# Final norm of a mixture-of-experts layer: all row tiles loaded during the seventh expert, the last two experts' rows put over the output

**Profiler page.** The page is one execution under the profiler, slowest core; times in us unless marked ns, Lnnn a source line. Parts: engine busy times, 40 slices in busy tenths (PEclk is TensorE's granted clock), DMA queues, the critical chain, the costliest instruction groups (busy, mean ns, idle before and its releaser), DMA issues.

```text
span 1090.2 us, 21113 instructions; the slowest of 8 cores (1081.2 to 1090.2 us)
## 1 busy us (share of the span) xinstructions
PE 978.6 (90%) x6505; PEld 521.5 (48%) x6505; DVE 508.1 (47%) x1233; ACT 520.7 (48%) x875; POOL 311.0 (29%) x429
## 2 busy tenths in 40 slices
PE   3999999999999999989825989999999999999990
PEld 1455565656655555545413444444444444444440
DVE  3566677677777767677653542121212020102452
ACT  2566676767776767678815413121222222131352
POOL 1123434444544442222101032131303130321144
PEclk9999999999999999999955999999999999999995
DMA  9995899979999998437799969999898989894993
GB/s 250 169 95 60 101 127 105 120 83 93 117 114 115 103 109 96 146 112 237 257 293 271 221 129 212 192 231 182 205 199 195 210 177 224 177 269 108 293 370 156
DMA packets 41691, 188.66 MB, mean 173 GB/s; under 512 B 5359, under 2 KB 5359, under 8 KB 32240
## 3 DMA queue, kind: packets, MB, share of 16 engines
q0 software_dynamic: 24880, 105.68, 63.5%
q1 hardware_dynamic: 16704, 81.62, 23.2%
HBM read 223.73 MB, written 71.30 MB: 271 GB/s over the span
## 4 chain that ended last, share of the span: by engine, by line
PE 77%; issue 6%; DVE 5%; DMA 5%; ACT 3%; POOL 2%; SPq 1%; DVEq 0%; another core or an unknown queue 0%; POOLq 0%; ACTq 0%
PE ps L1511 18%; PE ps L1537 16%; PE ps L524 14%; PE ps L569 5%; PE ps L1034 4%; PE ps L601 3%; PE ps L794 2%; PE ps L804 2%; DMA AR<-accd 2%; PE ps L898 1%; PE ps L945 1%; PE ps L1444 1%; DMA AR<-hsT 1%; DMA AR<-x1s,idxc 1%; PE ps L952 1%
## 5 line engine op out<-in xcount | busy, mean ns | idle before, releaser
L1511 PE MATMUL ps<-AR 128*128 128x512 bf16 x1024 | 228.6, 382 | 2.6 <-ACT AR L1622 2.6
L1537 PE MATMUL ps<-AR 128*128 128x512 bf16 x992 | 220.7, 379 | 2.2 <-ACT AR L1648 1.9
L524 PE MATMUL ps<-AR 128*128 128x512 bf16 x768 | 182.1, 380 | 0.1
L1648 ACT ACTIVATE AR<-ps 128x512 bf16<-128x512 f32 x128 | 75.5, 597 | 158.1 <-PE ps L1511 158.1
L1511 PEld LDWEIGHTS ps<-AR 128*128 128x128 bf16 x1024 | 94.1, 98 | 113.4 <-issue 6.6
L1537 PEld LDWEIGHTS ps<-AR 128*128 128x128 bf16 x992 | 94.1, 98 | 109.9 <-issue 2.8
L1622 ACT ACTIVATE AR<-ps 128x1024 bf16<-128x1024 bf16 x32 | 32.4, 1024 | 167.9 <-PE ps L1444 164.7
L524 PEld LDWEIGHTS ps<-AR 128*128 128x128 bf16 x768 | 71.6, 98 | 72.8 <-issue 2.5
L1575 DVE TENSOR_SCALAR AR<-ps,gcol 128x512 f32<-128x512 f32 x48 | 33.8, 746 | 135.7 <-PE ps L1537 127.5
L1692 POOL DMA_INDIRECT accd<-AR,idxc x24 | 38.2, 1590 | 148.8 <-DVE AR L1575 97.8
L558 DVE CAST AR<-ps 128x512 bf16<-128x512 f32 x96 | 65.8, 685 | 30.5 <-PE ps L524 30.4
(11 more groups left out here) (201 smaller groups left out, 1526.7 us busy)
## 6 DMA issues: line engine op xcount, KB each, us to landing
w<-w POOLq DMA_DIRECT2D x64, 512.0 KB, 15.5
AR<-w SPq DMA_DIRECT2D x32, 1024.0 KB, 12.6
AR<-w POOLq DMA_DIRECT2D x28, 1024.0 KB, 21.2
AR<-hs SPq DMA_DIRECT2D x16, 512.0 KB, 6.3
accd<-AR SPq DMA_DIRECT2D x16, 512.0 KB, 3.9
AR<-w SPq DMA_DIRECT2D x4, 2048.0 KB, 20.8
AR<-accd SPq DMA_DIRECT2D x16, 512.0 KB, 10.6
x1s<-AR SPq DMA_DIRECT2D x16, 256.0 KB, 2.8
```

The source lines that it names most:

```text
L524: mm = T.matmul(ps[:, 0:512], w[:, kk, 128 * (i % 2):128 * (i % 2 + 1)], g.hs_fm[b][:, 512 * kk:512 * (kk + 1)], start=(kk == 0), stop=(kk ...
L1511: mm = T.matmul(ps[:, 0:512], w1[:, kk, 128 * (m % 4):128 * (m % 4 + 1)], xe[:, KTOP * kk:KTOP * (kk + 1)], start=(kk == 0), stop=(kk == 7))
L1537: mm = T.matmul(pss[nh][:, 0:512], g.h_fm[kk][:, 128 * tm:128 * (tm + 1)], w2[:, kk % 4, 512 * nh:512 * (nh + 1)], start=(kk == 0), stop=( ...
L1648: A.activation(out=g.h_fm[m], in_=g.PS[(24 * e + m) % 6][:, 0:512], func=AF.Silu).then_inc(g.a_f1.sem, g.a_f1.up(e, m))
```

**Timings so far.**

| what | before |
|---|---|
| time, median of 3 | 1092.1 us |
| time of the profiled execution | 1091.73 us |
| its span, slowest of 8 cores | 1090.2 us (fastest 1081.2) |
| PE busy | 978.6 us, 90% |
| DVE, ACT, POOL busy | 508.1, 520.7, 311.0 us |
| chain that ended last | PE 77%, issue 6%, DVE 5%, DMA 5%, ACT 3%, POOL 2% |
| HBM read, written | 223.73 MB, 71.30 MB |

**Computes.**

```python
x = layernorm(x + attention(x))                 # per core 2048 x 1024; called x1 below
probs = softmax(x @ choice_w.T)                 # 8 experts
G, I = top_k(probs.T, 512)                      # each expert picks 512 of the 2048 rows
h = silu(x[I] @ w1)                             # 1024 -> 2048, per expert
out = zeros.at[I].add(G * (h @ w2))             # rows chosen by several experts add up
x = layernorm(x + out)                          # the last norm: all 2048 rows
```

**Modification.** All 16 tiles of `accd` are loaded when expert 5's rows have landed and expert 6's rows have been gathered: ten at once, six when PE is through with expert 6's `w1`. They have sixteen separate places (eight of their own, two in `oh`, four in `w1` buffers, two in an `xe` buffer). They are normalised without experts 6 and 7 and stored whole, in order. Expert 6's rows are now also normalised, into `er` (four places in `w2` buffers), beside being written to `accd`; that write now waits until all 16 tiles have been loaded. Expert 7's rows are gathered when those writes have landed and `er` has been written. At the end, `er` is written over the output when all 16 stores have landed, and expert 7's rows over that when `er` has landed. The partly masked writes of tiles 8 to 15 and their index list are gone. The last two `w2` loads now follow the 16 tile loads in SyncE's order.

```diff
-    g.d["fin"] = cols(own, D, 8) + lent
+    own8 = cols(own, D, 8)
+    two = lambda x: cols(x.bitcast(F32), D, 2)
+    g.d["fin"], g.d["er"] = own8 + two(oh) + lent[0:4] + two(g.xe[0]), lent[4:8]
...
+ROWS7, ROWS6 = 16, 20
...
         for tm in range(4):
+            if e >= ADDED:
+                dve_rows(g, V, e, tm)
+                if (e, tm) == (ADDED, 1):
+                    for t in range(4):
+                        dve_tile(g, V, t)
+                continue
...
+        if e == ADDED:
+            for t in range(4, NT):
+                dve_tile(g, V, t)
...
+def dve_rows(g, V, e, tm):
+
     if tm == 0:
         V.wait_ge(g.d_gy.sem, g.d_gy.at(e, 3))
+    x = (ROWS7 if e == E - 1 else ROWS6) + tm
     st = g.lnst_y[tm]
     for nh in range(2):
-        V.wait_ge(g.pe_f2.sem, g.pe_f2.at(e, tm, "half") if (tm, nh) == (3, 0) else g.pe_f2.at(e, tm))
+        V.wait_ge(g.pe_f2.sem, g.pe_f2.at(e, tm, "half") if (e, tm, nh) == (E - 1, 3, 0) else g.pe_f2.at(e, tm))
         dve_add(g, V, e, tm, nh)
         V.wait_ge(g.v_f2.sem, g.v_f2.at(e, 2 * tm + nh))
         op = V.bn_stats(out=st[:, 6 * nh:6 * (nh + 1)], in_=g.ysc[tm][:, 512 * nh:512 * (nh + 1)])
-    op.then_inc(g.v_bn.sem, g.v_bn.up("out", NT + tm))
-    V.wait_ge(g.v_bn.sem, g.v_bn.at("out", NT + tm))
-    V.bn_aggr(out=g.fnc[:, 2 * (NT + tm):2 * (NT + tm) + 2], in_=st[:, 0:12]).then_inc(g.v_mv.sem, g.v_mv.up("out", NT + tm))
+    op.then_inc(g.v_bn.sem, g.v_bn.up("out", x))
+    V.wait_ge(g.v_bn.sem, g.v_bn.at("out", x))
+    V.bn_aggr(out=g.fnc[:, 2 * x:2 * x + 2], in_=st[:, 0:12]).then_inc(g.v_mv.sem, g.v_mv.up("out", x))
...
-            if e == E - 1 and m in (9, 11, 13, 15):
-                act_fin(g, A, m // 2 - 4)
+            if e == E - 1 and m % 2 == 1:
+                act_fin(g, A, 4 + m // 2)
+            if e == E - 1 and m in (4, 6, 8, 10):
+                act_fin(g, A, ROWS6 + m // 2 - 2)
         for i in range(4):
             if e + 1 < E:
                 act_gx(g, A, e + 1, i)
+        if e == ADDED:
+            for t in range(4):
+                act_fin(g, A, t)
...
+        if e == ADDED:
+            pool_rows(g, P, e)
+            pool_early(g, P)
...
-        if ADDED <= e + 1 < E - 1:
-            pool_rows(g, P, e + 1)
 
 
 def pool_rows(g, P, e):
 
     for j in range(4):
         P.wait_ge(g.d_sc[j].sem, g.d_sc[j].at(e - 1))
-    if e == E - 1:
-        P.wait_ge(g.pe_f1.sem, g.pe_f1.at(e, 11))
     for j in range(4):
+        if e == E - 1:
+            P.wait_ge(g.a_fin.sem, g.a_fin.at(ROWS6 + j))
...
+        if Q == 4 * E - 2:
+            sp_early(g, Y)
         load_w2(g, Y, Q)
-
-
-
-
-
-def sp_final(g, Y):
+    for t in range(NT):
+        sp_store(g, Y, t)
...
+def sp_early(g, Y):
 
     for j in range(4):
-        Y.wait_ge(g.d_sc[j].sem, g.d_sc[j].at(E - 2))
-    for t in range(NT):
-        if t == 8:
-            Y.wait_ge(g.pe_f1.sem, g.pe_f1.at(E - 2, 15))
-            Y.wait_ge(g.pe_f2.sem, g.pe_f2.at(E - 2, 3))
-        d = g.d_fl[t // 2]
-        Y.dma_start(out=g.fin[t], in_=g.accd[128 * t:128 * (t + 1), :]).then_inc(d.sem, d.up(t))
-    for t in range(PLAIN):
-        Y.wait_ge(g.a_fin.sem, g.a_fin.at(t))
-        Y.dma_start(out=g.out[128 * t:128 * (t + 1), :], in_=g.fin[t]).then_inc(g.d_out.sem, g.d_out.up(t))
-    Y.wait_ge(g.d_out.sem, g.d_out.at(PLAIN - 1))
+        Y.wait_ge(g.d_sc[j].sem, g.d_sc[j].at(ADDED - 1))
+    Y.wait_ge(g.v_ix.sem, g.v_ix.at(E - 1))
+    Y.wait_ge(g.d_gy.sem, g.d_gy.at(ADDED, 3))
+    for t in range(10):
+        sp_tile(g, Y, t)
+    Y.wait_ge(g.pe_f1.sem, g.pe_f1.at(ADDED, 15))
+    for t in range(10, NT):
+        sp_tile(g, Y, t)
...
+def pool_early(g, P):
+
+    pool_scale(g, P, 0, 4)
+    pool_scale(g, P, ROWS6, ROWS6 + 4)
+    pool_scale(g, P, 4, 8)
+    for t in range(0, NT, 2):
+        P.wait_ge(g.d_fl[t // 2].sem, g.d_fl[t // 2].at(t + 1))
...
+def pool_put(g, P, e, tm):
+
+    src, x, d = (g.ysc, ROWS7, g.d_fo) if e == E - 1 else (g.er, ROWS6, g.d_er)
+    P.wait_ge(g.a_fin.sem, g.a_fin.at(x + tm))
     P.indirect_dma_start(out=g.out[:, :], out_offset=IndirectOffsetOnAxis(g.idxc[:, 4 * e + tm:4 * e + tm + 1], 0),
-                         in_=g.ysc[tm], in_offset=None).then_inc(g.d_fo.sem, g.d_fo.up(tm))
+                         in_=src[tm], in_offset=None).then_inc(d.sem, d.up(tm))
...
 def pool_final(g, P):
-    P.wait_ge(g.v_il.sem, g.v_il.at())
-    pool_scale(g, P, 0, 4)
+    pool_scale(g, P, 8, 12)
+    pool_scale(g, P, 12, NT)
     pool_rows(g, P, E - 1)
-    pool_scale(g, P, 4, 8)
-    pool_scale(g, P, 8, 12)
-    for t in range(8, 11):
-        pool_put(g, P, t)
-    pool_scale(g, P, NT, NT + 1)
-    pool_put(g, P, 11)
-    pool_scale(g, P, 12, 14)
-    pool_put(g, P, 12)
-    pool_scale(g, P, NT + 1, NT + 2)
-    pool_put(g, P, 13)
-    pool_last(g, P, 0)
-    pool_scale(g, P, 14, NT)
-    pool_last(g, P, 1)
-    pool_scale(g, P, NT + 2, NT + 3)
-    pool_put(g, P, 14)
-    pool_put(g, P, 15)
-    pool_scale(g, P, NT + 3, NT + 4)
-    pool_last(g, P, 2)
-    pool_last(g, P, 3)
-    P.wait_ge(g.d_op.sem, g.d_op.at(NT - 1))
+    pool_scale(g, P, ROWS7, ROWS7 + 1)
+    P.wait_ge(g.d_out.sem, g.d_out.at(NT - 1))
+    for tm in range(4):
+        pool_put(g, P, ADDED, tm)
+    for tm in range(4):
+        if tm < 3:
+            pool_scale(g, P, ROWS7 + tm + 1, ROWS7 + tm + 2)
+        if tm == 0:
+            P.wait_ge(g.d_er.sem, g.d_er.at(3))
+        pool_put(g, P, E - 1, tm)
     P.wait_ge(g.d_fo.sem, g.d_fo.at(3))
 
...
 def act_final(g, A):
-    for t in FINAL[4:]:
+    for t in range(12, NT):
         act_fin(g, A, t)
+    for tm in range(4):
+        act_fin(g, A, ROWS7 + tm)
```

More of the change, by code:

```diff
@@ L22 @@
 ADDED = 6
-PLAIN = 8
 EPS_L2, EPS_RMS, EPS_LN = 1e-6, 1e-5, 1e-5
@@ L83 @@
     ("pe_o", 1), ("v_o", 1), ("a_sum", 1), ("p_rms", 1), ("pe_ot", 1), ("a_ot", 1), ("p_wo", 1),
-    ("pe_wo", 1), ("v_res", 1), ("v_bn", 1), ("v_mv", 1), ("p_ln", 1), ("d_out", 16), ("d_op", 16), ("v_il", 1), ("d_gy", 16), ("d_fo", 16), ("v_rs", 1),
+    ("pe_wo", 1), ("v_res", 1), ("v_bn", 1), ("v_mv", 1), ("p_ln", 1), ("d_gy", 16), ("d_out", 16), ("d_er", 16), ("d_fo", 16), ("v_rs", 1),
     ("a_x1b", 1), ("a_x1f", 1), ("pe_xp", 1), ("a_xf", 1), ("pe_lg", 1), ("v_lg", 1), ("a_exp", 1), ("v_r2", 1),
@@ L245, in build_once @@
         g.d[n] = [g.cols8[:, 8 * i + 4 * u:8 * i + 4 * u + 4] for u in range(2)]
-    g.d["fnc"], g.d["idxl"], g.d["idxg"] = g.lgs, g.probs[:, 0:32], g.probs.bitcast(I32)[:, 64:80]
+    g.d["fnc"] = g.lgs
     g.d["oss"] = cols(g.oss8, 4, 2)
@@ L304 @@
 DIGITS = (4, 16, 16, 16, 16, 16, 16, 16)
-FINAL = (*range(12), 16, 12, 13, 17, 14, 15, 18, 19)
+ROWS7, ROWS6 = 16, 20
 PLACE = {
@@ L1376, in dve_search @@
     V.wait_ge(g.v_r2.sem, g.v_r2.at("pos"))
[L1379 to L1388, removed]
 def dve_split(g, V):
@@ L1558, in dve_moe @@
             dve_list(g, V, x)
-        if e == 1:
-            dve_rest(g, V)
-        if e == E - 1:
-            dve_final(g, V)
-            return
-        for tm in range(4):
-            V.wait_ge(g.pe_f2.sem, g.pe_f2.at(e, tm))
[L1566 to L1571, removed]
+        for tm in range(4):
+            if e >= ADDED:
[4 more added lines that the diff above has]
+                continue
+            V.wait_ge(g.pe_f2.sem, g.pe_f2.at(e, tm))
             if e > 0:
@@ L1582, in dve_moe, with dve_tile @@
                 dve_list(g, V, 1)
+        if e == ADDED:
+            for t in range(4, NT):
+                dve_tile(g, V, t)
+def dve_tile(g, V, t):
+    V.wait_ge(g.d_fl[t // 2].sem, g.d_fl[t // 2].at(t | 1))
+    dve_norm(g, V, "out", t, g.fin[t], g.fnc[:, 2 * t:2 * t + 2])
 def dve_add(g, V, e, tm, nh):
@@ L1763, in sp_moe, with sp_tile, sp_store @@
     for Q in range(4, 4 * E):
+        if Q == 4 * E - 2:
+            sp_early(g, Y)
         load_w2(g, Y, Q)
-def sp_final(g, Y):
-    for j in range(4):
-        Y.wait_ge(g.d_sc[j].sem, g.d_sc[j].at(E - 2))
-    for t in range(NT):
-        if t == 8:
-            Y.wait_ge(g.pe_f1.sem, g.pe_f1.at(E - 2, 15))
-            Y.wait_ge(g.pe_f2.sem, g.pe_f2.at(E - 2, 3))
-        d = g.d_fl[t // 2]
-        Y.dma_start(out=g.fin[t], in_=g.accd[128 * t:128 * (t + 1), :]).then_inc(d.sem, d.up(t))
-    for t in range(PLAIN):
-        Y.wait_ge(g.a_fin.sem, g.a_fin.at(t))
-        Y.dma_start(out=g.out[128 * t:128 * (t + 1), :], in_=g.fin[t]).then_inc(g.d_out.sem, g.d_out.up(t))
-    Y.wait_ge(g.d_out.sem, g.d_out.at(PLAIN - 1))
+    for t in range(NT):
+        sp_store(g, Y, t)
+def sp_tile(g, Y, t):
+    d = g.d_fl[t // 2]
+    Y.dma_start(out=g.fin[t], in_=g.accd[128 * t:128 * (t + 1), :]).then_inc(d.sem, d.up(t))
+def sp_store(g, Y, t):
+    Y.wait_ge(g.a_fin.sem, g.a_fin.at(t))
+    Y.dma_start(out=g.out[128 * t:128 * (t + 1), :], in_=g.fin[t]).then_inc(g.d_out.sem, g.d_out.up(t))
+def sp_early(g, Y):
+    for j in range(4):
+        Y.wait_ge(g.d_sc[j].sem, g.d_sc[j].at(ADDED - 1))
[6 more added lines that the diff above has]
+        sp_tile(g, Y, t)
```

(19 more changed lines are left out.)

**Forecast.** TensorE was taken to bound the kernel up to the last expert, then a tail: 16 to 17 us instead of 29, plus 1 us for queued puts, so 1092.1 - 12 = 1080 us; range 1075 to 1089 us, 8 times in 10.

**Effect.** Run time stayed within half a per cent, up by 0.38%.

The changed kernel is slower: 1095.9 us against 1091.8 us (medians of 20 runs each), a ratio of 1.0038 with a 95% interval of 1.0031 to 1.0045. That is 4.1 us lost where 12 had been forecast as gain.

A forecast was written before the change was run, and what follows sets the result against it.

The forecast's parts named there:

- The tail of 29 us behind TensorE is a backlog from the late tile loads.: End of kernel: tile loads wait for expert 6's last write, so norms, masked writes and expert 7's adds pile up, 29 us.
- The tiles move into free DMA time during expert 6.: During expert 6: the 8 MB of tiles load where DMA engines are busy 0.13 of the time at 990 to 1000 us.
- Norms and stores are done by 1045 to 1050 us.: Before TensorE's end: the tiles' norms and output stores should be finished by 1045 to 1050 us.
- Behind TensorE there remain only the last group's add, norm and put, 16 to 17 us.: After TensorE's last product: add, statistics, scale, ScalarE's work and group 3's put with landing, 16 to 17 us instead of 29.
- Expert 6's rows are put over by 1062 us and fit under TensorE's work.: After norms and stores: expert 6's rows put over in 5 us issue, some 10 us landing, until about 1062 us.
- The way named as strongest to the slower side: Tile 3 late, VectorE and ScalarE held, TensorE still 10 to 20 us, writes later: 1099 us; slower overall 0.08.

**Why the prediction was wrong.**

The main cause of the measured outcome: expert 7's rows come back from `accd` too late. The kernel's end follows the landing of that gather by a fixed time on every core, 38.3 us before and 32.1 us after. The change shortened that stretch by 6.2 us, and made the gather land 8.8 us later in the mean of the cores (0.7 us of it from earlier stages), at 1062.2 instead of 1051.9 us on the slowest. The first is what was gained, the second more than takes it back.

The gather lands later because it is issued later: counted from expert 5's last write, at 90.8 us instead of 82.0 in the mean. From its last issue it takes no longer than before (15.1 us to VectorE's first add, 15.8 before). Two things make the issue late, as the runs show.

- The chain of transfers begins late. The change puts expert 6's gather behind two loads of `w1` in GpSimd's order; it then took 22.4 us to land, and the tile loads wait for it. With it ahead of those loads it took 12.0 us, and expert 7's gather was issued at 88.1 us. It landed 1.9 us earlier in the mean and 5.0 us earlier on the slowest core, and the kernel took 1091.7 us instead of 1095.9, within the noise of the kernel before: this order alone is as large as the measured loss. About half of that is the mean (the mean of the cores' spans, over many executions, fell from 1088.4 to 1086.3 us), the rest that the slowest core is less far behind the others.
- Expert 6's rows may be written back only when all 16 tiles have landed. Counted from expert 5's last write, the first write-back went out at 69.7 instead of 35.3 us, and the last, on the slowest core, at 72.3 instead of 57.0 us. With the write-back and the wait on it left out, expert 7's gather was issued at 80.7 us, and the kernel took 1085.5 us.

Both kernels pay for a third thing: the gather shares full DMA engines with stores and loads that are still under way. With eight of the changed kernel's 16 stores left out it landed 6.2 instead of 13.7 us after its last issue, and the kernel took 1085.4 us. The runs without the write-back and without eight stores leave work out, so they show what hangs on these transfers, not what a complete kernel would reach.

Point by point:

- "The tail of 29 us behind TensorE is a backlog from the late tile loads." Only in part. The end already came a fixed 38.3 us after the landing of expert 7's gather; removing the backlog took 6.2 us off that, and no more.
- "The tiles move into free DMA time during expert 6." Right in kind: the stretch from 990 us went from 0.13 to 0.64. But the loads were issued only from 992 us on, because the gather ahead of them came in late, and the last landed at 1020 us.
- "Norms and stores are done by 1045 to 1050 us." This failed, too. The norms were (ScalarE's last ended at 1044.9 us), the stores were not: the last landed at 1063.8 us, behind 8 MB of loads, the write-back and the gather on engines that were full from 1000 to 1060 us. The prediction counted the free DMA time and never added up the bytes that the last 60 us would have to move.
- "Behind TensorE there remain only the last group's add, norm and put, 16 to 17 us." This is the step that failed: it was 30.8 us on the slowest core. That sum took it that groups 0 to 2 would be through when TensorE ends. As the gather landed at 1062.2 us, with TensorE's end at about 1063.5, VectorE had all four groups still to do (12.9 us), and the prediction has no term for this gather at all, nor for the write-back that it waits for: it put both at nothing without a reason. In none of the runs did the stretch behind TensorE fall under 19.4 us on any core.
- "Expert 6's rows are put over by 1062 us and fit under TensorE's work." They went out at 1067.9 to 1072.7 us and landed at 1075.9 us. Leaving them out took 6.0 us off the stretch from the gather's landing to the end, and the kernel took 1091.0 us, so they stood on the path. Over half of that was mere order: they were behind a scale on GpSimd that waited for expert 7's gather. With that scale moved behind them the stretch fell by 3.3 us and the kernel took 1092.1 us.
- The way named as strongest to the slower side (VectorE and ScalarE held by a norm, TensorE standing still for 10 to 20 us) was there in kind, with 3.0 us at most on one core and 0.7 us on the slowest. It is not shown to be part of the loss: the kernel before had such waits of up to 2.6 us as well, and kernels with waits of up to 3.5 us, in which the write-back or eight stores were left out, were 10 us faster. A late landing of expert 7's gather is not among the ways that the prediction names.

What was not tried is a kernel with both orders mended at once, or with the stores held back until the gather is in. Whether a complete kernel with this plan is faster than before stays open.

On queues, the Trainium skill (DMA: Bandwidth & Descriptors, section "Queues, rings and completion order") says that each DMA engine takes turns, packet by packet, between the queues that have work, and, of the queues of SyncE and ScalarE, that each DMA engine consumes their descriptors in ring order. The trace agrees on the first: from 1050 to 1060 us on the slowest core, with expert 7's gather in GpSimd's queue and the stores in SyncE's, SyncE's packets took 52.4% of the DMA engines' time and GpSimd's 49.4%. What it says on order does not speak of GpSimd's queue, but the packets of that queue show the same here: on the slowest core those of the two weight loads (8 KB each) start from 971.5 to 985.2 us, and those of expert 6's gather (4 KB), issued behind them, from 983 to 991.5 us. On each of the eight cores at least 218 of the loads' 256 packets had started before the first of the gather; with the gather issued first, none had.

**What to carry to other kernels.**

Before moving work off a tail, find the event that the end follows by a fixed time on every core (here the landing of one gather), and ask of the change whether that event comes earlier; an ordering chain that runs through DRAM (load all, write back, gather) makes it later even where each engine has less to do. When transfers are moved into free DMA time, add up the bytes from there to the end and look at which urgent small transfer will share the engines with them. On an engine that works in program order, put what is ready first: a swap of two items in GpSimd's order was worth about 3.6 us in one run and 2.7 us in another. Whether the two add up was not measured.

**What the runs showed of the hardware that was not expected.**

- A gather of 2 MB in four issues took from 6.2 to 22.4 us between its last issue and its landing, by what shared the DMA engines with it and what stood ahead of it in its queue. No single landing time can be used for it in a sum.
- The cores spread more after the change. In 18 executions of the changed kernel the slowest core's span was 9.9 to 15.0 us above the fastest's; in 33 of the kernel before it was 5.1 to 9.8 us, and in 10 with the gather ahead of the weight loads 7.1 to 10.7 us. The metric is the slowest core, and in the profiled executions it lost 4.1 us where the mean of the cores lost 2.6. With the puts of expert 6's rows left out, the mean of the cores' spans over many executions was 3.1 us below that of the kernel before, and the kernel was no faster.
